# Layer-1 weights loaded behind unit 0's gathered rows, and the rounded rows of both halves masked before their remainders

## The chip, the cores and the metric

The kernel runs on all 8 cores of one Trainium2 chip. Each core takes 64 of the 512 samples and works by itself; the cores exchange nothing. The metric is the device time of the slowest core, in microseconds. Before the change the median of three runs is 154.9 us (154.76 to 155.12).

## The reference, cut to what matters

Each sample looks up one row of 64 numbers in each of 32 tables. A two-layer interaction network runs over them, and three dense layers follow.

```python
e = jnp.stack([tbl_0[ids[:, 0]], ..., tbl_31[ids[:, 31]]], axis=1)   # (512, 32, 64)

def _cin_layer(h, h0, W, b):
    Wr = W.reshape(W.shape[0], Hn, Mn)
    x = jnp.einsum('bhd,bmd,ohm->bod', h, h0, Wr) + b[None, :, None]
    return jax.nn.relu(x)

x1 = _cin_layer(h0, h0, W1, b1)            # 32 x 32 products -> 128 outputs
direct2 = _cin_layer(x1[:, :64], h0, W2, b2)   # 64 x 32 products -> 128 outputs
z = jnp.sum(jnp.concatenate([x1[:, 64:], direct2], axis=1), axis=-1)
h = jnp.concatenate([z, dense_ctx], axis=1)
y = relu(relu(h @ W_top1 + b_top1) @ W_top2 + b_top2) @ W_top3
```

All of it is float32.

## The kernel before

A core's 64 samples are 8 units of 8 samples; a unit is 512 columns (8 samples by 64). For each unit, layer 1 multiplies a tile that holds every field four times with tiles of the fields rolled by some shift (`feat1`), and TensorE sums the products with the layer-1 weights. Since each product of two fields occurs twice, the kernel adds the two weight halves (`w1ab_sb`, into `w1_sb`) and takes each pair once; far pairs have their own weights (`w1x_sb`) and tile (`split_x`). Layer 2 multiplies the hidden rows, spread over the partitions (`xa_ps`), with the rolled fields (`feat2`), 16 tiles a unit. Many of these are split into a rounded part (ScalarE, `part`) and a remainder (GpSimd and VectorE, `rest`), so that TensorE runs fast passes.

The rows come by indirect loads (`gather`, L264, on GpSimd), two for each unit, 128 rows each. Units 1 to 7 go the long way: SP stores the gathered rows to memory (`store`, L303) and reads them back in copies and shifts (`load_same`, `load_roll`, `load_sides`). Unit 0 takes a short way that the change touches: its rows are split at once into a rounded part (ScalarE, L677, `row_part`) and a remainder (VectorE, L492, `row_rest`), both are masked by `mask_rows` (L473) into `rows_part` and `rows_rest`, and TensorE picks from them with a 0/1 matrix (`pick_part`, `pick_rest`, L804 to L808) the unshifted tile `same_ps`, the first four shifts (`first_roll`) and the far rows.

Each engine runs its instructions in the order written; the order is made by hand, with semaphores between engines. What stands around the change:

- SP: loads of the ids, of the pick matrix, of `w1ab` (512 KB, L354) and of `w1x` (128 KB, L355), then the stores, each of which waits for its unit's gathers.
- VectorE: zeros, the pick matrix widened, then for each of the two halves of unit 0's rows (`NG` is 2) the rounded mask, the remainder, the remainder's mask (L487 to L495); then the wait for `w1ab` and the sum of its halves (L497), the wait for `w1x` and its sum (L499), and only then unit 0's first products (`products1`, L410), which need ScalarE's copy of `same_ps` and TensorE's picks. Unit 0's layer-2 products (`products2`, L442) follow.
- ScalarE: rounds unit 0's rows as each gather lands, then issues the loads of the layer-2 weights (`w2_raw` 704 KB, `spread` 128 KB, `w2_whole` 320 KB, L678 to L680), copies `same_ps` to `same`, and so on; the layer-2 weights are rounded by `round_w2` (L664).
- TensorE: warm-up passes, then the picks (L813 to L827): three rounded picks behind both rounded masks, then, behind both remainder masks, the remainders and the other picks; then layer 1 of unit 0.

Of the kernel before, what the change touches and what calls it, by code (L numbers as in the profile page):

```python
# [5 lines left out]
ALU = mybir.AluOpType  # L6
ACT = mybir.ActivationFunctionType
AX = mybir.AxisListType
F32 = mybir.dt.float32
# [7 lines left out]
BATCH, F, D = 512, 32, 64  # L17
# [5 lines left out]
NG = UB // Q  # L23
# [85 lines left out]
def build(nc, ids, table, pick, spread, w1ab, w1x, consts, w2, wt1, wt2, ctxT, out):  # L109
# [16 lines left out]
    with ctx:  # L126
        def sb(name, shape, dt=F32):
            return ctx.enter_context(nc.sbuf_tensor(name, shape, dt))

        def sem(name):  # L130
            return ctx.enter_context(nc.semaphore(name))
# [3 lines left out]
        gathered = sb("gathered", [P, U, NG * D])  # L135
# [41 lines left out]
        row_part, row_rest = rest[:, NP - 2, 0:NG * D], feat2[:, 8, 0:NG * D]  # L177
        rows_part, rows_rest = part[:, NP - 2], part[:, NP - 1]
# [4 lines left out]
        first_roll, far_bank = banks[:, 2:2 + T1], banks[:, 7]  # L183
# [6 lines left out]
        s_gather0 = [sem(f"s_gather0_{n}") for n in range(NG)]  # L190
        s_gather = [sem(f"s_gather{u}") for u in range(U)]
        s_store = [sem(f"s_store{u}") for u in range(U)]
        s_zeros, s_pick, s_pick_ready, s_picked, s_spread = sem("s_zeros"), sem("s_pick"), sem("s_pick_ready"), sem("s_picked"), sem("s_spread")
        s_blank, s_w1x_part = sem("s_blank"), sem("s_w1x_part")
        s_rows_part, s_row_part, s_row_rest, s_rows_rest = sem("s_rows_part"), sem("s_row_part"), sem("s_row_rest"), sem("s_rows_rest")
# [106 lines left out]
        def _(sp):  # L302
# [48 lines left out]

            sp.dma_start(ids_sb[:], ids).then_inc(s_ids, 16)
            sp.dma_start(pick_raw[:], pick).then_inc(s_pick, 16)
            sp.dma_start(w1ab_sb, w1ab).then_inc(s_w1, 16)  # L354
            sp.dma_start(w1x_sb, w1x).then_inc(s_w1x, 16)  # L355
            store(1)
# [30 lines left out]
        def _(dve):  # L387
# [85 lines left out]
            def mask_rows(dst, src, n):  # L473
                cols = slice(n * D, (n + 1) * D)
                mask = mask_sb.unsqueeze(2).to_broadcast([P, Q, D])
                return nc.vector.tensor_tensor(dst.rearrange("p (q n) -> p q n", q=Q)[:, :, cols],
                                               src[:, cols].unsqueeze(1).to_broadcast([P, Q, D]), mask, ALU.mult)

            nc.vector.memset(zeros[:], 0.0).then_inc(s_zeros, 1)  # L479
            dve.wait_ge(s_zeros, 1)  # L480
            nc.vector.tensor_copy(split_x[XK:].rearrange("p (s n) -> p s n", s=2), zeros[XK:].unsqueeze(1).to_broadcast([XK, 2, 2 * P])).then_inc(s_blank, 1)
# [2 lines left out]
            dve.wait_ge(s_pick, 16)  # L484
            nc.vector.tensor_copy(pick_sb, pick_raw[:]).then_inc(s_pick_ready, 1)
            dve.wait_ge(s_consts, 16)
            for n in range(NG):  # L487
                cols = slice(n * D, (n + 1) * D)
                dve.wait_ge(s_gather0[n], 16)
                mask_rows(rows_part, gathered[:, 0], n).then_inc(s_rows_part, 1)  # L490
                dve.wait_ge(s_row_part, n + 1)
                nc.vector.tensor_tensor(row_rest[:, cols], gathered[:, 0, cols], row_part[:, cols].bitcast(F32),  # L492
                                        ALU.subtract).then_inc(s_row_rest, 1)
                dve.wait_ge(s_row_rest, n + 1)
                mask_rows(rows_rest, row_rest, n).then_inc(s_rows_rest, 1)  # L495
            dve.wait_ge(s_w1, 16)
# [75 lines left out]
            last = U - 1  # L572
# [180 lines left out]
        def _(pe):  # L753
# [50 lines left out]
            def pick_part(dst, first):  # L804
                return nc.tensor.matmul(dst, pick_sb[:, first:first + P], rows_part, start=True, stop=False)

            def pick_rest(dst, first):
                return nc.tensor.matmul(dst, pick_sb[:, first:first + P], rows_rest, start=False, stop=True)  # L808

            def shifted(j):  # L810
                return PICK_SHIFTED + Q * Q * j
# [3 lines left out]
            pick_part(same_ps, 0)  # L815
            pick_part(first_roll[:, 0], shifted(0))
            pick_part(first_roll[:, 1], shifted(1))
            pe.wait_ge(s_rows_rest, NG)
            pick_rest(same_ps, 0).then_inc(s_picked, 1)
            pick_rest(first_roll[:, 0], shifted(0))  # L820
            pick_rest(first_roll[:, 1], shifted(1)).then_inc(s_picked, 1)
            for j in (2, 3):
                pick_part(first_roll[:, j], shifted(j))
                last = pick_rest(first_roll[:, j], shifted(j))
            last.then_inc(s_picked, 1)
            pick_part(far_bank, XK)
            pick_rest(far_bank, XK).then_inc(s_picked, 1)  # L827
            pe.wait_ge(s_w1_ready, 1)
# [5 lines left out]
            for j in (4, 5):  # L834
                pick_part(first_roll[:, j - 4], shifted(j))
                last = pick_rest(first_roll[:, j - 4], shifted(j))
# [7 lines left out]
            for k, j in enumerate((6, 7)):  # L844
                pick_part(last_roll[:, k], shifted(j))
                last = pick_rest(last_roll[:, k], shifted(j))
# [40 lines left out]
            for n in range(N2 // P):  # L887
                for k in range(N1 // P):
                    if n == 0:
                        pe.wait_ge(s_t1_act if k % 2 else s_t1_dve, k // 2 + 1)  # L890
                    last = nc.tensor.matmul(top2_ps[:, n], wt2_sb[:, k, n * P:(n + 1) * P], t1[:, k],  # L891
                                            start=k == 0, stop=k == N1 // P - 1)
                last.then_inc(s_top2, 1)
            for k in range(N2 // P):
                pe.wait_ge(s_t2_act if k % 2 else s_t2_dve, 1)
                last = nc.tensor.matmul(y_ps, wt3_sb[:, k:k + 1], t2[:, k], start=k == 0, stop=k == N2 // P - 1)
# [69 lines left out]
```

## Time and profile before

| | |
|---|---|
| median of 3 runs | 154.9 us (154.76 to 155.12) |
| profiled execution, its own time | 155.38 us |
| its span, slowest core (core 1) | 153.6 us |
| spans of the 8 cores | 150.4 to 153.6 us |
| TensorE busy | 146.7 us (96%) |
| VectorE busy | 124.2 us (81%) |
| GpSimd busy | 124.2 us (81%) |
| ScalarE busy | 111.2 us (72%) |
| bytes moved by core 1's transfers | 26.08 MB, mean 170 GB/s |

The span runs from a core's first instruction to its last; the profiled execution's time is 1.8 us longer than it. Busy shares are means over stages with different limits: the opening of the kernel, in which unit 0 goes through all engines once, is a chain of waits, while later stages are filled by one engine. The views of a stretch therefore say more here than the whole.

### The profile page before, as it was taken

The numbers are of one execution on the slowest core, as the hardware profiler recorded it, in microseconds if no ns is written. First come the engines' busy times: TensorE is split into PE (matmuls) and PEld (weight loads), VectorE is DVE, ScalarE is ACT, GpSimd is POOL, SyncE is SP. The second block draws the span as 40 slices with busy tenths as digits, with TensorE's granted clock in tenths as the row PEclk, the third lists the DMA queues.
The fourth block names the chain that finished last, engine by engine and source line by source line (L and its number), as shares of the span: only waits on it lengthen the run. The fifth ranks groups of instructions, "written<-read, shape, count | busy, mean of one in ns | idle before, by whom it ended". The sixth has DMA issues, their size and how long they took to land.

```text
span 153.6 us, 2114 instructions; the slowest of 8 cores (150.4 to 153.6 us)
## 1 busy us (share of the span) xinstructions
PE 146.7 (96%) x512; PEld 94.6 (62%) x512; DVE 124.2 (81%) x136; ACT 111.2 (72%) x322; POOL 124.2 (81%) x102
## 2 busy tenths in 40 slices
PE   6996899999999999999999999999999999999974
PEld 5762455356556655765488647864777477676773
DVE  2185789999979499369999999799979982999651
ACT  3023956554684997499999897999997989798110
POOL 2764767976996799858999999999999999999000
PEclk9999999999999999999999999999999999999995
DMA  3668599869991889899228982794149221000000
GB/s 23 200 134 251 117 279 267 247 146 333 221 307 75 250 256 241 319 245 327 78 85 249 281 273 93 211 277 176 63 132 374 116 79 57 3 0 4 0 0 0
DMA packets 15822, 26.08 MB, mean 170 GB/s; under 512 B 2242, under 2 KB 4418, under 8 KB 15810
## 3 DMA queue, kind: packets, MB, share of 16 engines
q1 hardware_dynamic: 14722, 24.23, 52.2%
q0 software_dynamic: 512, 0.53, 2.6%
q10 hardware_dynamic: 576, 1.19, 2.5%
q8 instruction: 4, 0.07, 0.2%
q14 instruction: 8, 0.07, 0.1%
HBM read 21.87 MB, written 0.92 MB: 148 GB/s over the span
## 4 chain that ended last, share of the span: by engine, by line
PE 72%; DMA 8%; DVE 5%; issue 4%; POOL 4%; ACT 3%; SPq 2%; DVEq 1%; ACTq 0%
PE banks L767 15%; PE banks L788 14%; PE banks L792 14%; PE banks L789 13%; PE banks L782 12%; DMA gathered<-in_table,idx 4%; POOL gathered L265 3%; DMA roll<-rows 3%; DVE feat L442 2%; DVE feat L410 2%; PE banks L891 1%; DMA ids_sb<-in_ids 1%; PE banks L764 1%; ACT part L605 1%; PE banks L798 1%
## 5 line engine op out<-in xcount | busy, mean ns | idle before, releaser
L275 POOL TENSOR_TENSOR rest<-feat,part 128x512 fp32r<-128x512 f32 x80 | 106.9, 1372 | 8.0 <-ACT part L605 5.4
L442 DVE TENSOR_TENSOR feat<-banks,roll 128x1024 f32<-128x1024 f32 x64 | 75.3, 1214 | 7.6 <-ACT banks L625 6.5
L605 ACT ACTIVATE part<-feat 128x1024 fp32r<-128x1024 f32 (+1 forms) x62 | 55.4, 911 | 11.7 <-issue 4.5
L788 PE MATMUL banks<-part,w_part 128*128 128x512 f32 x100 | 46.1, 461 | 0.3 <-ACT part L605 0.3
L792 PE MATMUL banks<-rest,w_part 128*128 128x512 f32 x100 | 40.0, 430 | 0.2 <-DVE rest L450 0.2
L789 PE MATMUL banks<-part,w_rest 128*128 128x512 f32 x100 | 39.5, 395 | 0.0
L767 PE MATMUL banks<-feat,w_sb 128*128 128x512 f32 x64 | 29.4, 597 | 1.6 <-issue 1.3
L646 ACT ACTIVATE banks<-banks,consts_sb 128x64 f32<-128x64 f32 x104 | 30.2, 301 | 0.0
L782 PE MATMUL banks<-feat,w_whole 128*128 128x512 f32 x50 | 25.5, 592 | 0.0
L788 PEld LDWEIGHTS banks<-part,w_part 128*128 128x128 f32 x100 | 18.8, 188 | 9.4 <-ACT part L605 3.0
L792 PEld LDWEIGHTS banks<-rest,w_part 128*128 128x128 f32 x100 | 18.7, 188 | 8.8 <-issue 2.6
L789 PEld LDWEIGHTS banks<-part,w_rest 128*128 128x128 f32 x100 | 18.8, 188 | 7.2 <-issue 3.6
L646 ACT ACTIVATION_READ_ACCUMULATOR banks<-banks,consts_sb 128x1 f32 x104 | 23.2, 223 | 0.0
L265 POOL DMA_INDIRECT gathered<-in_table,idx x16 | 15.9, 995 | 7.4 <-issue 4.8
L767 PEld LDWEIGHTS banks<-feat,w_sb 128*128 128x128 f32 x64 | 11.9, 189 | 15.0 <-issue 12.9
L410 DVE TENSOR_TENSOR feat<-banks,roll 128x1024 f32<-128x1024 f32 x14 | 17.0, 1215 | 1.1 <-issue 1.0
L450 DVE TENSOR_TENSOR rest<-feat,part 128x512 fp32r<-128x512 f32 x20 | 16.8, 849 | 0.0
L782 PEld LDWEIGHTS banks<-feat,w_whole 128*128 128x128 f32 x50 | 9.5, 189 | 6.1 <-issue 4.7
L641 ACT ACTIVATE x<-banks,consts_sb 128x512 f32<-128x512 f32 x8 | 5.5, 689 | 5.8 <-PE banks L764 5.7
L802 PE MATMUL banks<-zeros 128*128 128x256 f32 x20 | 7.4, 553 | 1.2 <-DVE zeros L479 1.2
L625 ACT ACTIVATE banks<-xa 128x512 f32<-128x512 f32 x12 | 7.8, 650 | 0.0
L802 PEld LDWEIGHTS banks<-zeros 128*128 128x128 f32 x20 | 5.7, 291 | 2.5 <-DVE zeros L479 1.2
(63 smaller groups left out, 76.6 us busy)
## 6 DMA issues: line engine op xcount, KB each, us to landing
roll<-rows SPq DMA_DIRECT2D x56, 256.0 KB, 5.8
xa<-x SPq DMA_DIRECT2D x12, 256.0 KB, 2.5
same<-rows SPq DMA_DIRECT2D x7, 256.0 KB, 4.7
x_sides<-rows SPq DMA_DIRECT2D x14, 128.0 KB, 5.2
wt_sb<-in_wt SPq DMA_DIRECT2D x2, 512.0 KB, 6.5
rows<-gathered SPq DMA_DIRECT2D x7, 128.0 KB, 2.3
feat<-in_w ACTq DMA_DIRECT2D x1, 704.0 KB
feat<-in_w1ab SPq DMA_DIRECT2D x1, 512.0 KB
```

The lines of the kernel that those rows point to most:

```text
L265: pool.indirect_dma_start(gathered[:, u, n * D:(n + 1) * D], None, table, bass.IndirectOffsetOnAxis(ap=idx[:, u * NG + n:u * NG + n + 1], ...
L275: nc.gpsimd.tensor_tensor(rest[:, k], feat2[:, q], part[:, k].bitcast(F32), ALU.subtract).then_inc(s_rest_pool, 1)
L410: nc.vector.tensor_tensor(feat1[:, tiles], x.unsqueeze(1).to_broadcast([P, tiles.stop - tiles.start, N]), shifted, ALU.mult).then_inc(s_pa ...
L442: nc.vector.tensor_tensor(feat2[:, tiles], xa_ps[:, i].unsqueeze(1).to_broadcast([P, GROUP, N]), roll[:, u % ROLL_SLOTS, g * GROUP:(g + 1) ...
L450: nc.vector.tensor_tensor(rest[:, k], feat2[:, q], part[:, k].bitcast(F32), ALU.subtract).then_inc(s_rest_dve, 1)
L605: nc.scalar.activation(part[:, first:last + 1], feat2[:, tiles[0]:tiles[-1] + 1], ACT.Copy).then_inc(s_part, len(tiles))
L646: last = nc.scalar.activation(dst[:, cols], src[:, cols], ACT.Relu, bias=bias, accum_out=z[:, u * UB + b:u * UB + b + 1])
L767: nc.tensor.matmul(ps, w1_sb[:, tile], feat1[:, tile], start=start, stop=stop).then_inc(s_mult1, 1)
L782: nc.tensor.matmul(ps, whole_weights(u, q), feat2[:, q], start=start, stop=stop).then_inc(s_mult2, 1)
L788: nc.tensor.matmul(ps, w2_part[:, w], part[:, k], start=start, stop=False)
L789: nc.tensor.matmul(ps, w2_rest[:, w], part[:, k], start=False, stop=stop).then_inc(s_mult2, 1)
L792: nc.tensor.matmul(ps, w2_part[:, w], rest[:, k], start=start, stop=stop).then_inc(s_mult2, 1)
```

## The change

Three edits. SP waits for both gathers of unit 0 before it issues the loads of `w1ab` and `w1x`. VectorE makes the rounded mask and the remainder of both halves first, and masks the two remainders after that. TensorE takes the rounded pick of the third shift (`shifted(2)`) ahead of its wait for the remainders.

```diff
             sp.dma_start(ids_sb[:], ids).then_inc(s_ids, 16)
             sp.dma_start(pick_raw[:], pick).then_inc(s_pick, 16)
+            for n in range(NG):
+                sp.wait_ge(s_gather0[n], 16)
             sp.dma_start(w1ab_sb, w1ab).then_inc(s_w1, 16)
             sp.dma_start(w1x_sb, w1x).then_inc(s_w1x, 16)
...
+            def split_row(n):
+                cols = slice(n * D, (n + 1) * D)
+                dve.wait_ge(s_row_part, n + 1)
+                nc.vector.tensor_tensor(row_rest[:, cols], gathered[:, 0, cols], row_part[:, cols].bitcast(F32),
+                                        ALU.subtract).then_inc(s_row_rest, 1)
...
             dve.wait_ge(s_consts, 16)
+            dve.wait_ge(s_gather0[0], 16)
+            mask_rows(rows_part, gathered[:, 0], 0).then_inc(s_rows_part, 1)
+            split_row(0)
+            dve.wait_ge(s_gather0[1], 16)
+            mask_rows(rows_part, gathered[:, 0], 1).then_inc(s_rows_part, 1)
+            split_row(1)
             for n in range(NG):
-                cols = slice(n * D, (n + 1) * D)
-                dve.wait_ge(s_gather0[n], 16)
-                mask_rows(rows_part, gathered[:, 0], n).then_inc(s_rows_part, 1)
-                dve.wait_ge(s_row_part, n + 1)
-                nc.vector.tensor_tensor(row_rest[:, cols], gathered[:, 0, cols], row_part[:, cols].bitcast(F32),
-                                        ALU.subtract).then_inc(s_row_rest, 1)
                 dve.wait_ge(s_row_rest, n + 1)
                 mask_rows(rows_rest, row_rest, n).then_inc(s_rows_rest, 1)
             dve.wait_ge(s_w1, 16)
...
             pick_part(first_roll[:, 1], shifted(1))
+            pick_part(first_roll[:, 2], shifted(2))
             pe.wait_ge(s_rows_rest, NG)
             pick_rest(same_ps, 0).then_inc(s_picked, 1)
             pick_rest(first_roll[:, 0], shifted(0))
             pick_rest(first_roll[:, 1], shifted(1)).then_inc(s_picked, 1)
-            for j in (2, 3):
-                pick_part(first_roll[:, j], shifted(j))
-                last = pick_rest(first_roll[:, j], shifted(j))
-            last.then_inc(s_picked, 1)
+            pick_rest(first_roll[:, 2], shifted(2))
+            pick_part(first_roll[:, 3], shifted(3))
+            pick_rest(first_roll[:, 3], shifted(3)).then_inc(s_picked, 1)
```

## Rows read from the trace of the kernel before

**Rows 1.** The spans of the cores, with the granted TensorE clock.
```profile
core 1: 153.6 us, clock 0.989
...
core 3: 152.3 us, clock 0.986
...
core 7: 151.7 us, clock 1.000
```

**Rows 2.** Core 1 by stretch: start:end, length, busy us by engine, clock, DMA, GB/s.
```profile
0.00:20.00 20.00, 16.70 (x49) 11.00 (x50) 10.07 (x22) 8.43 (x13) 11.61 (x16) 1.00 0.63 148
20.00:30.00 10.00, 9.72 (x27) 4.52 (x26) 9.91 (x10) 5.60 (x7) 7.92 (x8) 1.00 0.99 281
30.00:40.00 10.00, 9.97 (x33) 5.87 (x32) 9.87 (x12) 5.27 (x9) 7.82 (x8) 1.00 0.79 228
```

**Rows 3.** Order of time, VectorE, core 1: start, us, line, operation, idle before.
```profile
7.46 0.43 DVE L476 TENSOR_TENSOR part<-gathered,consts_sb 128x256 fp32r<-128x256 f32 x1 [2.37 <-DMA gathered<-in_table,idx]
7.80 0.22 DVE L492 TENSOR_TENSOR feat<-gathered,rest 128x64 f32<-128x64 f32 x1
8.05 0.43 DVE L476 TENSOR_TENSOR part<-feat,consts_sb 128x256 fp32r<-128x256 f32 x1
...
9.32 0.69 DVE L497 TENSOR_TENSOR w_sb<-feat 128x512 f32<-128x512 f32 x1
9.93 0.29 DVE L499 TENSOR_TENSOR w1x_sum<-feat 128x128 f32<-128x128 f32 x1
10.78 1.28 DVE L410 TENSOR_TENSOR feat<-same,banks 128x512 f32<-128x512 f32 x2 [0.56 <-PE banks L808]
13.69 1.22 DVE L410 TENSOR_TENSOR feat<-same,banks 128x1024 f32<-128x1024 f32 x1 [1.62 <-remote]
...
19.81 3.49 DVE L442 TENSOR_TENSOR feat<-banks,roll 128x1024 f32<-128x1024 f32 x3 [0.87 <-PE banks L841]
...
25.99 1.22 DVE L410 TENSOR_TENSOR feat<-banks,roll 128x1024 f32<-128x1024 f32 x1
```

**Rows 4.** The same view of VectorE on core 7.
```profile
18.32 3.49 DVE L442 TENSOR_TENSOR feat<-banks,roll 128x1024 f32<-128x1024 f32 x3 [0.88 <-PE banks L841]
```

**Rows 5.** Order of time, ScalarE and its queue (ACTq), core 1.
```profile
7.38 0.57 ACT L677 ACTIVATE rest<-gathered 128x64 fp32r<-128x64 f32 x2 [4.62 <-DMA gathered<-in_table,idx]
7.70 0.34 ACTq L678 DMA_DIRECT2D feat<-in_w  x1
...
10.15 0.60 ACT L682 ACTIVATE same<-banks 128x512 f32<-128x512 f32 x1 [2.20 <-PE banks L808]
```

**Rows 6.** Order of time, TensorE, core 1.
```profile
8.96 0.93 PE L805 MATMUL banks<-part,rest 128*128 128x512 f32 x3 [0.36 <-issue]
9.73 0.85 PE L808 MATMUL banks<-part,rest 128*128 128x512 f32 x3
```

**Rows 7.** Order of time, SP's queue, core 1.
```profile
1.69 0.42 SPq L354 DMA_DIRECT2D feat<-in_w1ab  x1
...
11.29 4.80 SPq L305 DMA_DIRECT2D rows<-gathered  x2
```

**Rows 8.** Core 1 by quarters of a microsecond, columns as in rows 2.
```profile
5.00:5.25 0.25, 0.25 (x2) 0.16 (x2) 0.09 (x1) 0.00 (x0) 0.25 (x1) 1.00 1.00 377
...
6.50:6.75 0.25, 0.25 (x2) 0.25 (x1) 0.00 (x0) 0.00 (x0) 0.25 (x1) 1.00 0.87 127
...
9.75:10.00 0.25, 0.25 (x3) 0.21 (x2) 0.25 (x2) 0.00 (x0) 0.10 (x1) 1.00 0.74 250
...
13.25:13.50 0.25, 0.25 (x1) 0.00 (x0) 0.00 (x0) 0.00 (x0) 0.25 (x1) 1.00 1.01 393
```

**Rows 9.** Order of time, GpSimd, core 1: unit 0's second gather.
```profile
4.65 0.94 POOL L265 DMA_INDIRECT gathered<-in_table,idx  x1 [0.27 <-issue]
```

**Rows 10.** The chain that ended last, in order of time, core 1.
```profile
0.75 1.98 DMA ids_sb<-in_ids
...
19.22 4.46 DMA roll<-rows
```

## The prediction

> **What bounds the kernel now.** I read the spans of the cores first. Core 1 ends last at 153.6 us, core 3 follows at 152.3 and core 7 at 151.7 [rows 1]. The profiled execution took 155.38 us, so 1.8 us lie around its span; the median of the three timed runs, 154.9 us, is 0.5 us lower, so that their slowest core needed about 153.1.
>
> Next, the busy time by stretch. From 30 to 40 us TensorE is busy for 9.97 of 10 us. From 20 to 30 us VectorE is busy for 9.91 of 10 us [rows 2]. So behind 20 us there is a full VectorE and then a full TensorE, and before it a chain of short waits for unit 0. A microsecond lost ahead of 20 us has nothing to be made up in. The cores bear this out: on core 1 the first layer-2 product of unit 0 starts at 19.81 us [rows 3], on core 7 at 18.32 [rows 4]; that is 1.5 us apart, and their spans differ by 1.9. So I pass a slip of that point on to the end one for one.
>
> Then VectorE's order of time on core 1 [rows 3], which is the path before that point. It takes up the gathered rows of unit 0 at 7.46, works on them until 9.32, adds the two layer-1 weight halves at 9.32 **without waiting** (their load has long landed), adds the far weights at 9.93 until 10.22, idles 0.56 us and starts the first layer-1 product at 10.78. What ends that idle time is ScalarE's copy of the picked rows, from 10.15 for 0.60 us [rows 5], behind TensorE's picks, whose rounded parts start at 8.96 and remainders at 9.73 [rows 6]. One more pause, 1.62 us ahead of 13.69 [rows 3], is put down to "remote"; cores 0, 2 to 7 do not show it, and its cause is not in any row.
>
> Last, who moves what. The layer-1 weights (512 KB) are issued at 1.69, their far part (128 KB) 0.46 us later [rows 7]. The transfers of that stretch run at 377 GB/s at 5 us and have fallen to 127 at 6.5 us, before the rows are taken up at 7.46 [rows 8]. The layer-2 weights (704, 320 and spread 128 KB) start at 7.70 on ScalarE's queue [rows 5], and the traffic goes up again only at 9.75 [rows 8].
>
> **The change, part by part.** *VectorE's order.* Six operations stay six; the first two masks come forward, the two remainder masks go back. By their starts a mask takes 0.34 us and a subtraction 0.25 [rows 3], together 1.86. With both gathers in, the second rounded mask ends 0.93 us behind the first start instead of 1.27, so TensorE may start 0.34 us sooner. If the first gather lands well ahead of the second, its mask and subtraction are done by then, and behind the second gather only 0.34 + 0.25 + 2 x 0.34 = 1.27 us are left.
>
> *TensorE's picks.* The third shift's rounded pick goes ahead of the remainder wait: the same 10 passes; three rounded picks took 0.77 us from 8.96 to the first remainder at 9.73 [rows 6], so a fourth some 0.26, in time in which TensorE waits for VectorE anyway. Nothing is added to the path.
>
> *The gathers of unit 0.* Their issue on GpSimd is not touched: the second ends at 4.65 + 0.94 = 5.59 [rows 9]. Without 640 KB beside them they can land sooner. Bound from below zero gain (7.4 to 7.7 us as now); from above, a small load needed 1.98 us from the start of its issue [rows 10], some 0.42 of it issue as for the load at 1.69 [rows 7], so about 1.6 us behind the end of an issue; 5.59 + 1.6 = 7.2. I take 7.2, a gain of up to 0.5 us. With VectorE's order the remainder masks would be done at 7.2 + 1.27 = 8.5 instead of 9.32, and the first product could start at about 9.9 instead of 10.78: **0.9 us won, if nothing else were late**.
>
> *The layer-1 weights.* SP waits for both gathers, so the load goes out at about 7.25 instead of 1.69. Behind it in SP's queue are the far weights and the stores; the first store went out at 11.29 [rows 7], when SP is free again since about 8.1, so this costs SP nothing. But VectorE's wait for these weights stands ahead of unit 0's first product, and everything on VectorE is queued behind it, TensorE's layer 1 and ScalarE's copies waiting for those in turn. So the landing counts. The trace of before has no load of this size beside another bulk load, so I bound it. Lower end, alone: 1.98 us as for the small load [rows 10] plus 0.524 MB at 377 GB/s [rows 8] = 1.4 us; 7.25 + 3.4 = 10.6. Upper end, shared: ScalarE issues its 704 KB in the same instant, behind the rounding of the second gather's rows (now 7.70, 0.3 us after 7.38 [rows 5]; then also 7.2 to 7.5). If the two queues take turns, 0.524 + 0.721 = 1.245 MB must pass before the layer-1 load is through, at the 393 GB/s of 13.25 us 3.2 us and at the 250 of 9.75 us 5.0 [rows 8]: 7.25 + 1.98 + 3.2 to 5.0 = 12.4 to 14.2. Nearest is the shared end, as both issues fall within some tenths of a microsecond, but the SP one is a little ahead; I take **12.1**. Then 0.61 + 0.29 us of additions [rows 3], and the first product starts at 13.0 instead of 10.78: **2.2 us later** (ends: 0.7 and 4.3). The 0.9 us won by the rows lies wholly under this wait.
>
> The Trainium skill speaks against such a move in general: "DMA: Bandwidth & Descriptors", section "Rules for kernel authors", advises issuing a load early and waiting for its semaphore late. The trace agrees as far as it goes: the wait for these weights cost VectorE 0 us at 9.32 [rows 3].
>
> *What else is pushed.* 0.655 MB more pass after 7.25, at 377 GB/s 1.7 us of traffic. Unit 1's shifted rows, behind its gathers and stores, landed at 19.22 + 4.46 = 23.68 [rows 10]. Pushed by 1.7 they come at 25.4, while VectorE uses them at 25.99 in its own order [rows 3] and would be 2.2 us later, at 28.2. So this is covered by the first slip. Without that cover it costs nothing on core 1, and about 0.9 us on a core without the pause, where that product stands 1.5 us earlier, at 24.5 [rows 3, 4].
>
> **Sum.** 0 (picks) + 0 (row order, hidden) + 2.2 (wait for the weights) on a slowest core of 153.1 + 1.8: 154.9 + 2.2 = **157.1 us**. Against the profiled execution: if core 1's pause returns behind the new wait, 153.6 + 2.2 + 1.8 = 157.6; if the wait swallows it, core 3 ends last with 152.3 + 2.2 + 1.8 = 156.3. The forecast lies between.
>
> **Rivals.** *A: the load passes nearly alone.* The layer-1 load, ahead by some tenths, is through at 10.6, the product starts at 11.5, 0.7 late: 155.6 us. For it: its issue comes first. Against: the ramp between 7.70 and 9.75 [rows 5, 8] leaves time for both to be queued. The Trainium skill, "DMA: Bandwidth & Descriptors", section "Anatomy of one DMA — SWDGE (gpsimd) path", fits a DMA issued from GpSimd with 2.0 us plus its bytes at 436 GB/s; by that fit 3.2 us, a landing at 10.45, and an estimate of 155.5 us, and no run here shows it for this queue. *B: not slower.* The same wait, but the weights are in before VectorE has need of them. It decides at a landing of 9.9: then additions end at 10.8, where the first product stands now; at a landing by 9.0 the 0.9 us of the rows come through in full, 154.0 us. For it: the gathers might land much earlier than 7.2 once alone, SP's wait ending with them. Against: 9.0 is 1.75 us behind the issue, less than the 1.98 us that a load of 8.5 KB took [rows 10], and GpSimd's issue holds the second gather to 5.59. *C: more than the slip.* The 0.655 MB hold unit 1's and unit 2's gathers, stores and loads by more than the chain moves, or one core's weights land at the upper end, 14.2: +4.3, 159.2 us. The slowest of 8 cores counts, which speaks for some of it. *D: the slip is taken up before the end.* Against it stand the two full engines [rows 2]; it would give 154.9.
>
> **How the numbers follow.** Forecast (1.4 to 3.0 us late) 0.58, A 0.20, C 0.11; B with a gain 0.05, and 0.06 for a tie, by B at its point of balance or D. About 0.2%, 0.3 us, is what a measurement can tell here from no change. So faster 0.05, same 0.06, slower 0.89. The range goes from A less the case that core 1's pause vanishes (155.6 - 0.3 = 155.3) to just short of C's end (159.0).
>
> **What the profile would show.** Right: VectorE idle for about 3.5 us ahead of the addition of the layer-1 weights, its releaser the load; rows masked by about 8.5; the first product near 13 and the first layer-2 product near 20 to 22 on all cores; layer-2 weights and layer-1 weights moving in one stretch from 9 us; behind 30 us the same full TensorE. A shows as an addition at 10.6, B as an addition without wait, C as VectorE waiting at unit 1's products for shifted rows, D as a later first layer-2 product with the same end. Wrong I would be if SP's load gets ahead of ScalarE's, if the cores differ much more than now, or if the longer idle TensorE is granted a lower clock ahead of 20 us, where it was 1.00 [rows 2].

## The result, and the profile after

The changed kernel takes **161.87 us** (median; 154.69 for the kernel before beside it). The ratio is 1.0465, with an interval of 1.0445 to 1.0485: 7.2 us slower. Slower was forecast, at 157.1 us within 155.3 to 159.0; the slip is three times the 2.2 us of the forecast and lies outside the range. The profiled execution took 161.9 us, 1.8 us more than its longest span, that of core 3. (In three of the kernels below, e3b_fill14, e3c_fill11 and e9_w2_later, some cores were granted a lower clock through every execution, so these have no ratio: their openings ahead of 27 us are read, and the times of e3c and e9 stand, without an interval, beside that of the kernel before on the same chip in the same condition.)

The spans of the cores, with the granted clock; all eight lie between 157.7 and 160.1, and the clock of these three is 0.965 to 0.968, lower than before [rows 1]:

```profile
core 1: 157.7 us, clock 0.966
core 3: 160.1 us, clock 0.965
core 7: 159.4 us, clock 0.968
```

The order of time of VectorE on core 3, after (start, us, line, operation, idle time before it and what ended it), the rows that answer to [rows 3, 4]:

```profile
5.88 0.46 DVE L478 TENSOR_TENSOR part<-gathered,consts_sb 128x256 fp32r<-128x256 f32 x1 [1.09 <-DMA gathered<-in_table,idx]
7.16 0.43 DVE L478 TENSOR_TENSOR part<-gathered,consts_sb 128x256 fp32r<-128x256 f32 x1 [0.69 <-DMA gathered<-in_table,idx]
7.64 0.75 DVE L478 TENSOR_TENSOR part<-feat,consts_sb 128x256 fp32r<-128x256 f32 x2
15.69 0.74 DVE L505 TENSOR_TENSOR w_sb<-feat 128x512 f32<-128x512 f32 x1 [7.29 <-DMA feat<-in_w1ab]
16.55 2.40 DVE L412 TENSOR_TENSOR feat<-same,banks 128x512 f32<-128x512 f32 x3
25.85 2.36 DVE L444 TENSOR_TENSOR feat<-banks,roll 128x1024 f32<-128x1024 f32 x2 [2.86 <-PE banks L849]
```

The same core before, first layer-1 product and first layer-2 product (core 3 is compared with itself, as core 1 had the pause of its own before):

```profile
11.00 2.42 DVE L410 TENSOR_TENSOR feat<-same,banks 128x512 f32<-128x512 f32 x3 [0.58 <-ACT same L682]
18.32 3.49 DVE L442 TENSOR_TENSOR feat<-banks,roll 128x1024 f32<-128x1024 f32 x3 [0.87 <-PE banks L841]
```

What the edit aimed at did happen: the gathered rows came sooner (5.88 and 7.16; 7.06 to 7.85 for the second half over the eight cores) and all four masks are done by 8.4. Then VectorE stands for 7.29 us, and what ends that is the load of the layer-1 weights. The chain that ended last (start, us, what) has the same thing as its longest DMA piece on core 3:

```profile
7.22 8.44 DMA feat<-in_w1ab
```

SP's queue and ScalarE's queue of core 3 show that the two big loads leave within 0.05 us of each other, as the forecast had it; ScalarE's copy of the picked rows, which ended the idle time before, is done by 9.8, and nothing waits for it any more:

```profile
7.22 0.33 SPq L356 DMA_DIRECT2D feat<-in_w1ab  x1
7.60 0.48 SPq L357 DMA_DIRECT2D feat<-in_w1x  x1
```

```profile
7.17 0.35 ACTq L686 DMA_DIRECT2D feat<-in_w  x1
9.17 0.60 ACT L690 ACTIVATE same<-banks 128x512 f32<-128x512 f32 x1 [1.75 <-PE banks L816]
```

The two loads are moved side by side, as the profile's list of issues shows (size, then us from issue to landing): the 704 KB load, first by 0.05 us, lands only 0.4 us ahead of the other. Before the change the same 704 KB took 4.3 to 6.2 us on the five cores for which the profile lists it.

```profile
feat<-in_w ACTq DMA_DIRECT2D x1, 704.0 KB, 8.1
feat<-in_w1ab SPq DMA_DIRECT2D x1, 512.0 KB, 8.4
```

TensorE of core 3, after. The last pick ends at 10.76, then it has nothing until 17.37. The eight layer-1 passes took 3.60 us before (from 12.03); now they take 6.31:

```profile
10.36 0.40 PE L816 MATMUL banks<-part,rest 128*128 128x512 f32 x1
17.37 6.31 PE L775 MATMUL banks<-feat,w_sb 128*128 128x512 f32 x8 [6.61 <-DVE feat L412]
23.11 0.79 PE L772 MATMUL banks<-split_x,w1x_split 128*128 128x512 f32 x1
```

Why, core 3 by stretch shows (start:end, length, busy us of TensorE, its weight loads, VectorE, ScalarE and GpSimd, granted clock, DMA share, GB/s):

```profile
10.00:13.00 3.00, 0.76 (x4) 0.28 (x2) 0.00 (x0) 0.00 (x0) 0.47 (x1) 1.00 1.00 301
13.00:15.00 2.00, 0.00 (x0) 0.00 (x0) 0.00 (x0) 0.00 (x0) 0.00 (x0) 1.00 0.90 294
15.00:16.00 1.00, 0.00 (x0) 0.00 (x0) 0.31 (x1) 0.00 (x0) 0.30 (x1) 0.92 0.59 209
16.00:22.00 6.00, 4.63 (x6) 2.08 (x7) 5.25 (x9) 4.23 (x6) 4.65 (x6) 0.50 0.71 145
22.00:23.00 1.00, 1.00 (x2) 0.33 (x2) 0.98 (x2) 0.00 (x0) 1.00 (x1) 0.66 0.94 222
30.00:40.00 10.00, 9.69 (x28) 4.69 (x27) 9.87 (x10) 5.86 (x8) 8.74 (x7) 1.00 0.46 121
```

From 11 to 15 us TensorE, VectorE and ScalarE stand, and the DMA engines are at least 90% busy, at about 300 GB/s. From 16 to 22 us the clock granted to TensorE is 0.50, the lower of its two levels (1.2 GHz), behind the idle time; behind 30 us TensorE and VectorE are about as full as before [rows 2].

So core 3's 7.8 us more of span (152.3 to 160.1) divide into **5.55** ahead of the first layer-1 product (11.00 to 16.55), **1.98** between it and the first layer-2 product (18.32 - 11.00 = 7.32 before, 25.85 - 16.55 = 9.30 after), and 0.27 behind that (152.3 - 18.32 = 133.98 before, 160.1 - 25.85 = 134.25 after). All eight cores say the same: on their mean the first product comes at 16.26 instead of 10.79, 5.5 later, and the second interval takes 8.97 instead of 7.33 (core 1's pause left out), 1.6 longer. Together that is 7.1 of the 7.2 us.

### The profile page after: what moved, and what is told of

Read it like the earlier page. It is cut to its first block, busy times and chain, and to the rows that moved or that the text cites. A ratio compares the mean times of both kernels' runs of the same rounds, so it can differ in the third digit from the quotient of the medians.

```text
span 160.1 us, 2115 instructions; the slowest of 8 cores (157.7 to 160.1 us)
## 1 busy us (share of the span) xinstructions
PE 148.7 (93%) x512; PEld 95.7 (60%) x512; DVE 124.1 (78%) x136; ACT 111.4 (70%) x322; POOL 124.0 (77%) x102
## 4 chain that ended last, share of the span: by engine, by line
PE 76%; DVE 7%; issue 6%; DMA 5%; POOL 2%; ACT 1%; SPq 1%; DVEq 0%
PE banks L775 18%; PE banks L796 14%; PE banks L800 13%; PE banks L797 13%; PE banks L790 12%; DMA feat<-in_w1ab 5%; DVE feat L444 4%; POOL rest L275 2%; DVE feat L412 2%; PE banks L899 2%; PE banks L772 1%; PE banks L806 1%; PE banks L894 1%; PE banks L849 1%; ACT part L613 1%
## 5 line engine op out<-in xcount | busy, mean ns | idle before, releaser
L275 POOL TENSOR_TENSOR rest<-feat,part 128x512 fp32r<-128x512 f32 x80 | 107.0, 1372 | 10.4 <-ACT part L613 10.1
L444 DVE TENSOR_TENSOR feat<-banks,roll 128x1024 f32<-128x1024 f32 x64 | 75.2, 1214 | 10.5 <-ACT banks L633 7.5
L775 PE MATMUL banks<-feat,w_sb 128*128 128x512 f32 x64 | 31.8, 642 | 6.9 <-DVE feat L412 6.9
L775 PEld LDWEIGHTS banks<-feat,w_sb 128*128 128x128 f32 x64 | 12.9, 205 | 22.0 <-issue 12.6
L265 POOL DMA_INDIRECT gathered<-in_table,idx x16 | 15.7, 981 | 11.3 <-DMA gathered<-in_table,idx 7.6
L810 PE MATMUL banks<-zeros 128*128 128x256 f32 x20 | 6.8, 512 | 1.2 <-DVE zeros L487 1.2
```

The lines of the kernel that those rows point to most:

```text
L265: pool.indirect_dma_start(gathered[:, u, n * D:(n + 1) * D], None, table, bass.IndirectOffsetOnAxis(ap=idx[:, u * NG + n:u * NG + n + 1], ...
L275: nc.gpsimd.tensor_tensor(rest[:, k], feat2[:, q], part[:, k].bitcast(F32), ALU.subtract).then_inc(s_rest_pool, 1)
L444: nc.vector.tensor_tensor(feat2[:, tiles], xa_ps[:, i].unsqueeze(1).to_broadcast([P, GROUP, N]), roll[:, u % ROLL_SLOTS, g * GROUP:(g + 1) ...
L775: nc.tensor.matmul(ps, w1_sb[:, tile], feat1[:, tile], start=start, stop=stop).then_inc(s_mult1, 1)
```

## The experiments

The theory after the result: the wait on SP is the whole loss. Issued at 7.2, the layer-1 load shares the DMA queues with the layer-2 load and lands at 14 to 16, and the TensorE left idle behind it is granted half its clock for some microseconds. Rivals: the new order of the picks or masks costs something; the load is late for its size alone and not for its neighbour; the clock takes no part in the end time.

**Each half alone.** e1_order_only is the change without the wait:

```diff
-            for n in range(NG):
-                sp.wait_ge(s_gather0[n], 16)
             sp.dma_start(w1ab_sb, w1ab).then_inc(s_w1, 16)
```

> VectorE's and TensorE's new order alone; the layer-1 weights are loaded at the start as before. My theory (the whole loss comes from the late load and from what it leads to): no loss, the remainder masks done up to 0.4 us sooner where the second gather lands later than the first, so 154.3 to 154.8 us against 154.7. Rival (part of the loss comes from the new order, by remainders that reach TensorE later): above 155.2 us.

154.77 us, ratio 1.0007 [0.9974, 1.0039]. VectorE, core 1: the weights are there when it wants them, and the copy of the picked rows ends the idle time, as in [rows 3].

```profile
9.03 0.69 DVE L503 TENSOR_TENSOR w_sb<-feat 128x512 f32<-128x512 f32 x1
10.51 2.42 DVE L410 TENSOR_TENSOR feat<-same,banks 128x512 f32<-128x512 f32 x3 [0.60 <-ACT same L688]
```

On the mean of the cores the first product starts at 10.86 (10.79 before): the order neither costs nor gains anything that can be seen.

e2_wait_only has VectorE's and TensorE's order of before, and the wait:

```diff
+            for n in range(NG):
+                sp.wait_ge(s_gather0[n], 16)
             sp.dma_start(w1ab_sb, w1ab).then_inc(s_w1, 16)
```

> SP's wait for both gathers alone; VectorE and TensorE in the order of before. My theory: all of the loss is here, 161.5 to 162.3 us, VectorE's addition of the layer-1 weights again near 15 to 16 us. Rival (the two edits make the loss together): 2 us or more below the 161.9 of the whole change.

162.59 us, ratio 1.0524 [1.0450, 1.0597]: the whole loss. VectorE on core 4, the one that ends last, waits the longest of all:

```profile
16.80 0.76 DVE L499 TENSOR_TENSOR w_sb<-feat 128x512 f32<-128x512 f32 x1 [8.55 <-DMA feat<-in_w1ab]
```

**The neighbour taken away.** In e4_w2_behind ScalarE issues the layer-2 loads only when the layer-1 load has landed:

```diff
+            act.wait_ge(s_w1, 16)
             act.dma_start(w2_raw, w2[:, NWF:]).then_inc(s_w2, 16)
```

> The whole change, and ScalarE issues the layer-2 weights only when the first layer-1 weights have landed, so that these pass alone. My theory (the load is late because it shares the 16 engines with the layer-2 weights): the addition at 10.5 to 11.5 us instead of 15.7, the granted clock at 1.00, 155.2 to 157 us; the layer-2 weights land at about 15 to 16 us, where they are needed. Rival (the load alone is as late, by its issue and its own rate): addition at 13 us or later, above 159 us.

158.53 us, ratio 1.0251 [1.0196, 1.0306]. The weights are added at 10.9 to 12.5 instead of 14.1 to 16.3. But the wait also holds what is queued behind it on ScalarE. On core 5 the copy of the picked rows, which ran at 9.17 on core 3 of the change, starts at 13.20:

```profile
11.85 0.34 ACTq L687 DMA_DIRECT2D feat<-in_w  x1
13.20 0.60 ACT L691 ACTIVATE same<-banks 128x512 f32<-128x512 f32 x1 [5.72 <-issue]
```

Two more runs give the queues to the layer-1 load without that fault. e4b_w2_on_sp issues the layer-2 loads on SP's queue, behind the layer-1 loads:

```diff
             sp.dma_start(w1x_sb, w1x).then_inc(s_w1x, 16)
+            sp.dma_start(w2_raw, w2[:, NWF:]).then_inc(s_w2, 16)
+            sp.dma_start(spread_sb[:], spread).then_inc(s_spread, 16)
+            sp.dma_start(w2_whole[:], w2[:, 0:NWF]).then_inc(s_w2_whole, 16)
...
-            act.dma_start(w2_raw, w2[:, NWF:]).then_inc(s_w2, 16)
```

> The whole change, with the three loads of the layer-2 weights and of the spread matrix issued on SP's queue right behind the layer-1 weights, instead of on ScalarE's queue beside them: the same bytes at the same time, without the wait that held ScalarE's copy in e4. My theory (turns between two queues make the layer-1 load late): it passes first, addition at 10.8 to 12 us, first layer-1 product 0.9 us later, clock at 1.00 or shortly lower, 155.5 to 157.5 us. Rival (the bytes in flight count, whatever the queue): addition at 14 us or later, above 160 us.

158.01 us, ratio 1.0155 [1.0113, 1.0196]; additions from 10.5 to 13.3. Core 1 of it is what the forecast's rival A described (first product 11.35, clock 1.00); on core 3 the far weights come 1.6 us behind the others:

```profile
core 1: 151.3 us, clock 1.000
core 3: 155.8 us, clock 0.978
```

```profile
11.80 0.69 DVE L508 TENSOR_TENSOR w_sb<-feat 128x512 f32<-128x512 f32 x1 [3.18 <-DMA feat<-in_w1ab]
13.44 0.29 DVE L510 TENSOR_TENSOR w1x_sum<-feat 128x128 f32<-128x128 f32 x1 [0.95 <-DMA feat<-in_w1x]
```

e9_w2_later only moves ScalarE's three layer-2 issues behind its copy of the picked rows, from 7.2 to 9.2 us:

```diff
+            act.wait_ge(s_picked, 1)
+            nc.scalar.activation(same[:, 0], same_ps, ACT.Copy).then_inc(s_first_same, 1)
             act.dma_start(w2_raw, w2[:, NWF:]).then_inc(s_w2, 16)
```

> The whole change, with ScalarE's three loads of the layer-2 weights and of the spread matrix issued behind its copy of the picked rows (about 9.7 us) instead of ahead of it (7.2): no wait is added, only the order of ScalarE's instructions. The layer-1 weights get 2.5 us on the queues to themselves. My theory (the neighbour's rows make the load late, and the lateness makes the idle stretch behind which the clock falls): addition at 10.8 to 12.3 us, clock 1.00 or low for a short stretch, 1 to 2 us above before, against 7 for the change. Rival (the layer-1 load alone is late): 4 us or more above before.

160.49 us beside 158.73 for the kernel before, 1.8 more, without an interval, so the opening is the evidence here. Additions at 10.4 to 12.2, the first product at 12.13 on the mean. VectorE of core 7, the latest:

```profile
12.24 0.69 DVE L505 TENSOR_TENSOR w_sb<-feat 128x512 f32<-128x512 f32 x1 [3.80 <-DMA feat<-in_w1ab]
13.05 2.41 DVE L412 TENSOR_TENSOR feat<-same,banks 128x512 f32<-128x512 f32 x3
20.37 3.49 DVE L444 TENSOR_TENSOR feat<-banks,roll 128x1024 f32<-128x1024 f32 x3 [0.87 <-PE banks L849]
```

Two microseconds of head start for the layer-1 load bring the first product 4.1 us forward (16.26 in the change, 12.13 here, both on the mean).

**By size or by turns?** e7_w1x_late leaves the 512 KB where they were and lets only the 128 KB of far weights wait for the gathers:

```diff
+            sp.dma_start(w1ab_sb, w1ab).then_inc(s_w1, 16)
             for n in range(NG):
                 sp.wait_ge(s_gather0[n], 16)
-            sp.dma_start(w1ab_sb, w1ab).then_inc(s_w1, 16)
             sp.dma_start(w1x_sb, w1x).then_inc(s_w1x, 16)
```

> One size changed: the 512 KB of layer-1 weights are loaded at the start as before, and only the 128 KB of far weights wait for the gathers. If the queues share the engines by bytes, these 128 KB land within some 3 us of their issue, near 10.5 us, and the loss is under 1 us (154.5 to 155.6 us). If the queues take turns row by row (128 rows of 1 KB against the first 128 rows of 5.5 KB), they land as late as the 512 KB did, near 13 to 15 us, and the time is 158 us or more.

160.49 us, ratio 1.0292 [1.0242, 1.0342]. A load of a quarter of the size is added almost as late (14.24 on the mean, against 15.24 for the 512 KB in the change). VectorE of core 6, the latest; SP had issued that load at 8.28, so it took 7.4 us (5.3 on core 1, the earliest):

```profile
9.41 0.69 DVE L505 TENSOR_TENSOR w_sb<-feat 128x512 f32<-128x512 f32 x1
15.63 0.29 DVE L507 TENSOR_TENSOR w1x_sum<-feat 128x128 f32<-128x128 f32 x1 [5.53 <-DMA feat<-in_w1x]
```

So 128 KB beside the layer-2 load take longer than 512 KB ahead of it (in e9, core 7, from 7.26 to 12.24, 5.0 us). Lateness goes with the neighbour far more than with the load's own bytes. Turns in which a short piece of one queue (1 KB a partition) alternates with a long piece of the other (5.5 KB a partition) would do that. The plain alternative, that what was issued first is moved first, does not fit the change: there the 704 KB load left first and still took 8.1 us, though its bytes at 300 GB/s are 2.4 us. That the two shared the queues is shown; the length of a turn is argued.

e8_w2_rows tests that from the other side: the change, with the 704 KB load cut by columns into pieces of at most 1.5 KB a partition.

```diff
-            act.dma_start(w2_raw, w2[:, NWF:]).then_inc(s_w2, 16)
+            for q in range(0, T2 - NWF, W2_CUT):
+                stop = min(q + W2_CUT, T2 - NWF)
+                act.dma_start(w2_raw[:, q:stop], w2[:, NWF + q:NWF + stop]).then_inc(s_w2, 16)
```

> The whole change, with the 704 KB of layer-2 weights loaded in four column slices (rows of 1.5 KB, one of 1 KB) instead of one load with rows of 5.5 KB. Same bytes, same queue, same start. If the two queues take turns row by row, each 4 KB row of the layer-1 weights now waits behind 1.5 KB instead of 5.5: some 0.72 MB pass before it is through instead of 1.25, addition at 11.5 to 13 us instead of 15.7, 157.5 to 159.5 us. If they share by bytes, nothing changes: addition near 15, 161.5 us or more.

160.51 us, ratio 1.0206 [1.0085, 1.0328]. With shorter pieces beside it the layer-1 load is in sooner, on the mean of the cores at 13.64 instead of 15.24; the far weights behind it are added at 14.84 instead of 16.05. VectorE, core 3:

```profile
12.50 0.69 DVE L506 TENSOR_TENSOR w_sb<-feat 128x512 f32<-128x512 f32 x1 [4.10 <-DMA feat<-in_w1ab]
14.22 0.35 DVE L508 TENSOR_TENSOR w1x_sum<-feat 128x128 f32<-128x128 f32 x1 [1.02 <-DMA feat<-in_w1x]
```

The sign is that of turns, but the test does not separate them from a later neighbour. On core 3 the four issues take 2.05 us, so that ScalarE's queue comes to the spread matrix and the other layer-2 load at 9.27 and 10.30, in the change at 7.55 and 8.11. A later neighbour alone brought 4.1 us in e9.

```profile
7.18 2.05 ACTq L689 DMA_DIRECT2D feat<-in_w  x4
9.27 1.00 ACTq L690 DMA_DIRECT2D spread_sb<-in_spread  x1
10.30 0.49 ACTq L691 DMA_DIRECT2D w_whole<-in_w  x1
```

**The clock.** e3_fill is the change with eight more matmuls of zeros (16 passes) behind the picks, ahead of TensorE's wait for the weights; nobody reads what they write.

```diff
             pick_rest(far_bank, XK).then_inc(s_picked, 1)
+            for _ in range(FILL):
+                nc.tensor.matmul(banks[:, 1, 0:2 * P], zeros[:, 0:P], zeros[:], start=True, stop=True)
             pe.wait_ge(s_w1_ready, 1)
```

> The whole change, with 8 more warm-up products of TensorE into a bank that nothing uses yet, put between unit 0's picks and its first layer-1 product, so that TensorE does not idle for 6.6 us. My theory (about 2.0 us of the loss are TensorE's passes at the lower granted clock behind that idle stretch, the rest the landing): granted clock 1.00 ahead of 25 us, layer 1's first 8 passes in about 3.6 us instead of 6.3, 159.9 us. Rival (the lower clock is hidden beside VectorE and ScalarE): 161.9 us with the clock at 1.00.

161.78 us, ratio 1.0471 [1.0399, 1.0543]: as a total it missed what was expected. By cores it shows the mechanism: the fill shortened the idle time, and cores 2, 4 and 6 kept the full clock, with 7.3 us between the two products and spans of 156.0 to 156.7; on the five others the clock fell and they took 158.4 to 159.7. Cores 1 and 4 make a pair, since their weights landed within 0.05 us of each other. VectorE of core 1, then of core 4:

```profile
16.25 2.41 DVE L413 TENSOR_TENSOR feat<-same,banks 128x512 f32<-128x512 f32 x3
24.45 3.49 DVE L445 TENSOR_TENSOR feat<-banks,roll 128x1024 f32<-128x1024 f32 x3 [1.75 <-issue]
...
16.30 2.40 DVE L413 TENSOR_TENSOR feat<-same,banks 128x512 f32<-128x512 f32 x3
23.61 3.49 DVE L445 TENSOR_TENSOR feat<-banks,roll 128x1024 f32<-128x1024 f32 x3 [0.87 <-PE banks L852]
```

Their stretch from 17 to 21 us, core 1 and core 4 (columns as above, granted clock third from the end), and their spans:

```profile
17.00:21.00 4.00, 3.92 (x6) 1.88 (x7) 3.25 (x5) 3.33 (x5) 3.18 (x4) 0.61 0.79 219
17.00:21.00 4.00, 3.67 (x8) 1.41 (x8) 3.25 (x5) 3.29 (x5) 3.09 (x4) 1.00 0.76 179
```

```profile
core 1: 158.4 us, clock 0.973
core 4: 156.2 us, clock 0.997
```

Core 1 is granted 0.61 there and starts the first layer-2 product 0.84 us later; at the end it is 2.2 us behind. The 0.84 is the clock's; the rest comes behind the opening and its cause isn't in these rows. What TensorE did just before differs little: the fill ended at 14.6 on core 1 and 14.3 on core 4, and both stood until 17.1.

e3b_fill14 and e3c_fill11 carry more of it (FILL = 14 and 11).

> As e3, with 14 additional products instead of 8: 8 took 3.6 us, from about 10.9 to 14.5, and TensorE then still idled for 2.5 us, and on five cores the clock fell behind that. 14 reach to about 17.2 us, where the first layer-1 product is there on the slow cores. My theory (two microseconds of the loss are TensorE's passes at the lower clock): clock 1.00 on all cores from 11 to 27 us, 7.3 us from the first layer-1 product to the first layer-2 product on every core, 159.9 us. Rival (the clock costs the slowest core nothing): 161.5 us or more with the clock at 1.00.

> As e3, with 11 additional products, which reach from about 10.9 to 15.9 us. My theory (the lower clock is worth about 2 us on the slowest core): clock 1.00 on nearly all cores, 7.3 us from the first layer-1 product to the first layer-2 product, 5 us above before instead of 7. Rival (the clock costs nothing at the end): 7 us above before with the clock at 1.00.

178.36 us, and 164.95 beside 158.73 for the kernel before, neither with a ratio. For e3c that is 6.2 us more, between the 5 of the theory and the 7 of the rival, so what the clock costs as a total stays open. Ahead of 27 us both held the full clock on most cores. With 11 it was seven of the eight, on which the first layer-2 product comes 7.3 us behind the first product (core 4: 15.85 to 23.16), although the first product is as late as in the change (16.41 on the mean). So late weights alone do not lengthen that interval; the clock does. On the eighth core, core 3, the clock fell, and the interval took 8.4 us (17.03 to 25.40).

**Could the aim be had otherwise?** The rows did land earlier once the 640 KB were out of their way, so three kernels keep the new order and load the weights early but elsewhere. e5_early issues them on ScalarE's queue, second and third there; e6a_w1_pick and e6b_w1_w1x_pick leave them on SP's and put the pick matrix behind the first, or behind both:

```diff
             act.dma_start(consts_sb[:], consts).then_inc(s_consts, 16)
+            act.dma_start(w1ab_sb, w1ab).then_inc(s_w1, 16)
+            act.dma_start(w1x_sb, w1x).then_inc(s_w1x, 16)
...
             sp.dma_start(ids_sb[:], ids).then_inc(s_ids, 16)
-            sp.dma_start(pick_raw[:], pick).then_inc(s_pick, 16)
             sp.dma_start(w1ab_sb, w1ab).then_inc(s_w1, 16)
+            sp.dma_start(pick_raw[:], pick).then_inc(s_pick, 16)
             sp.dma_start(w1x_sb, w1x).then_inc(s_w1x, 16)
```

> A version that may beat both: the new order of VectorE and TensorE, and both layer-1 loads as the second and third on ScalarE's queue, at about 1.2 us, so that they need not queue behind the pick matrix on SP's. My theory (the gathers of unit 0 are held by the tail of the layer-1 load, which the trace of the change shows at 5.8 and 7.2 us instead of 7.5): the load passes by about 5 us, the remainders are masked by 8.5 to 8.9 us, the first layer-1 product starts at 10.0 to 10.4 instead of 10.9, 153.8 to 154.5 us, 0.3 to 0.9 below before. Rival (the load still lies in the gathers' way, or holds the ids and the pick matrix): 154.7 us or more.

> A version that may beat both: the new order of VectorE and TensorE, no wait on SP, and SP's loads in the order ids, 512 KB of layer-1 weights, pick matrix, far weights. In e5 the pick matrix (128 rows of 0.7 KB) and the layer-1 weights took turns on two queues from 2.3 to 7 us and held the gathers; on one queue the weights start at 2.3 us and should be through by 4.5, ahead of the gathers at 5.0. My theory: remainders masked 0.3 to 0.7 us sooner than before, 0.2 to 0.6 us below before. Rival (the same rows pass in the same stretch whatever their order, and the gathers still wait for the last of them): within 0.3 us of before.

> As e6a, with the pick matrix behind both layer-1 loads. Theory: like e6a, if the pick matrix lands by about 6 us; rival: the pick matrix, which VectorE waits for ahead of the rows, comes after the first gather and takes the gain back, at or above before.

Ratios 1.0015 [0.9979, 1.0052], 0.9954 [0.9912, 0.9995] and 0.9990 [0.9946, 1.0034]. In e5 the first product comes at 11.09 on the mean, where 10.0 to 10.4 was expected: the pick matrix, beside the weights now, is cast at 6.7 to 7.7 instead of 4.5 to 4.7, as on core 4:

```profile
6.96 0.35 DVE L489 CAST rest<-pick_raw 128x368 fp32r<-128x368 f16 x1 [4.97 <-DMA pick_raw<-in_pick]
```

e6a's interval ends just below 1, but its profile has the first product at 10.93 on the mean of the cores, 0.14 later than before, so nothing in it explains a gain. No version here clearly beats the kernel before.

## Why the prediction was right in direction and wrong in size

**The order of masks and picks at nothing: right.** e1 gives 1.0007. The 0.34 us by which TensorE might have started sooner don't show.

**The gathers sooner, 7.2 taken: right.** On core 3 the second mask starts at 7.16 and the load leaves at 7.22 (7.25 forecast). That the gain of these rows lies wholly under the weights' wait is right too: the copy is done at 9.8, the wait ends at 15.7.

**One for one behind the first layer-2 product: right.** 133.98 and 134.25 us from there to the end on core 3. Unit 1's loads added nothing beyond the 0.27, and rival D is out. That they added nothing is in part luck: a push of 1.7 us was forecast, but unit 1's first store left 5.2 us later on core 3 (SP's queue before, then after), and only the slip of 7.5 us covered it.

```profile
10.25 5.91 SPq L305 DMA_DIRECT2D rows<-gathered  x2
...
15.46 1.52 SPq L305 DMA_DIRECT2D rows<-gathered  x2
```

**The landing of the layer-1 weights: the step that failed.** "I take 12.1", with 14.2 as the far end, gave 2.2 us; measured 15.7 on core 3 and, by the additions, 14.1 to 16.3 on the eight cores, so 5.5 us. The mechanism, sharing with ScalarE's load, was the right one; it was sized wrongly in two ways. First, the forecast took a value below its own shared bounds (12.4 to 14.2) because SP's issue would be "a little ahead"; it was 0.05 us behind. Second, the bounds let only the two loads through, 1.245 MB. At the 300 GB/s of the stretch that takes 4.2 us, and 7.22 + 1.98 + 4.2 = 13.4. The other 2.3 us are 0.7 MB at that rate, and the trace has them: between 7.22 and 15.66 core 3 moved 8.44 us times 227 GB/s, 1.92 MB. ScalarE's spread matrix and other layer-2 load (0.46 MB), the far weights (0.13 MB) and the next gathers were all queued by then. On core 4 the five weight loads, issued from 7.07 to 7.93, land from 14.6 to 16.4: nearly the whole batch ends together. e7 shows how little the load's own bytes count. In e9, with the neighbour moved by 2 us, the additions at 10.4 to 12.2 lie from just below the "alone" bound of 10.6 to 1.6 us above it.

The Trainium skill, "DMA: Bandwidth & Descriptors", section "Queues, rings and completion order", says that a DMA engine serves the queue rows in turn and changes over between packets. The trace agrees in that the two loads ran side by side: 704 and 512 KB landed after 8.1 and 8.4 us. How much passes in one turn, no run here shows. By the fit of the Trainium skill, "DMA: Bandwidth & Descriptors", section "Anatomy of one DMA — SWDGE (gpsimd) path", the estimate in the prediction had the weights in at 10.45; the trace has 15.66. The rule of the Trainium skill, "DMA: Bandwidth & Descriptors", section "Rules for kernel authors", to issue a load early and wait for it late, is borne out by e1 against e2 (1.0007 and 1.0524).

**The clock at nothing: the second miss.** The forecast named a lower clock among what would make it wrong, but gave it neither a price nor a chance. Ahead of the first layer-2 product it cost 1.98 us on core 3 and 1.6 on the mean; with the clock held and the weights as late that interval was 7.3 us again (e3c). It is a consequence of the first miss: with first products at 11.2 to 13.1 the clock held on seven of eight cores (e9), with 15.5 to 17.2 it fell on all eight (after).

**The rivals.** C comes nearest by its second half, a landing at the upper end of 14.2 us: at 159.2 it is still 2.7 us short. Its first half, unit 1 held beyond the slip, does not show (0.27 us). A is what four cores of e4b show (first product 11.35 to 11.79, A had 11.5) and e9 nearly; it was priced at 0.7 us, and e9 costs 1.8. B is out: every core waited for the weights, 5.7 to 7.9 us.

How far two numbers of the opening carry, on the mean of the eight cores, against the measured ratio (of 154.7 us; for e3c and e9 the plain difference, without an interval):

| kernel | first product | from it to the first layer-2 product | both, later than before | measured, us later |
|---|---|---|---|---|
| before | 10.79 | 7.33 | | |
| e1, order only | 10.86 | 7.32 | 0.1 | 0.1 |
| after | 16.26 | 8.97 | 7.1 | 7.2 |
| e2, wait only | 16.32 | 8.85 | 7.1 | 8.1 |
| e3, fill 8 | 16.67 | 8.01 | 6.6 | 7.3 |
| e3c, fill 11 | 16.41 | 7.44 | 5.7 | 6.2 |
| e4, layer 2 behind | 13.64 | 8.32 | 3.8 | 3.9 |
| e4b, layer 2 on SP | 12.77 | 8.18 | 2.8 | 2.4 |
| e7, far weights late | 14.45 | 8.70 | 5.0 | 4.5 |
| e8, shorter pieces | 15.07 | 9.08 | 6.0 | 3.2 (1.3 to 5.1) |
| e9, layer 2 later | 12.13 | 7.52 | 1.5 | 1.8 |

All but e8 agree within about 1 us, though the time is the slowest core's and these are means. e8's profiled opening is later than its time accounts for, and that stays open.

## What to carry to other kernels

A load that is moved behind a wait is to be priced beside everything that leaves at the same moment on the other queues: if a long load goes out there, take the landing at the end of the whole batch, whatever the size of your own, and look whether your wait and that load's issue hang on the same event, as here. Then ask how long TensorE stands until the late landing and read in the trace which clock it is granted behind such a gap; that is a term of the sum. To give bulk its place, put it behind the urgent load in the same queue or issue it later (e4b, e9; both still lose to loading the weights early, as e1 does), and see what else is queued behind a wait that does so (e4).

## What the runs showed of the hardware that was not expected

- Two loads issued 0.05 us apart on SP's and ScalarE's queues, 512 and 704 KB, kept the smaller one out for 8.44 us on core 3; a 128 KB load in its place took 5.3 to 7.4 (e7).
- The neighbour in four loads instead of one (pieces of at most 1.5 KB a partition, issued over 2.05 us on core 3) brought the smaller load in 1.6 us sooner on the mean (e8).
- With TensorE idle from 10.8 to 17.4 us the granted clock fell from 1.00 to 0.50 shortly before 16 us and came back shortly before 23 (core 3, after); the eight layer-1 passes took 6.31 us instead of 3.60.
- With 16 passes of fill and much the same pause behind them (14.6 to 17.1 and 14.3 to 17.1), one core was granted 0.61 and the other 1.00. What decides between them isn't settled.
